# Another head and another order of matmuls in a two-layer kernel with gathered weights

### What is the reference?

```python
# x: (128, 32, 512); subjects, slots: (128,) indices into 32 and 24 table rows
w, b = weights[subjects], biases[subjects]            # (128, 32, 32), (128, 1, 32)
x = x + einsum('bct,bcd->bdt', x, w) + transpose(b, (0, 2, 1))
A, Bm = lora_As[slots], lora_Bs[slots]                # (128, 512, 16), (128, 16, 512)
base = einsum('bti,oi->bto', x, W) + b1               # W: (512, 512)
h = einsum('bti,bir->btr', x, A)
x = x + base + einsum('btr,bro->bto', h, Bm) * 2.0
```

### What was edited?

w0's table is no longer spread by a matmul: four transfers put it on the four groups of partitions, and DVE places the blocks of tiles 0 and 1 from it, adding the identity. b0's matmuls come first on TensorE, b1's after the first two `to_x2t`. A is no longer split as a table: for each tile ACT casts four matrices into `w_cat` and POOL subtracts to get their low parts. In the main loop TensorE computes the first half of tile t + 1 after `to_x2t` of tile t + 2 and ahead of h times B of tile t; `ht` and its parts have two buffers. The two index vectors are one transfer.

```diff
+        def a_place(part, t, j):
+            at = a_at[t % 2] + RANK * j
+            return w_cat[:, part, :, at:at + RANK]
+        def a_of(slot):
+            return a_raw[:, bass.ds(slot, 1), :].rearrange("p a (k r) -> p (a k) r", k=CHUNKS)
+        def block_place(t, j):
+            rows = slice(ROWS * j, ROWS * (j + 1))
+            return w_blk[t % 2][rows, rows].rearrange("p (a d) -> p a d", a=1)
+        def block_of(subject, j):
+            return s_all[ROWS * j:ROWS * (j + 1), bass.ds(subject, 1), :]
 ...
-            sp.dma_start(s_raw[:], w0).then_inc(s_in, 16)
-            sp.dma_start(index[:, 0, :], subj.rearrange("(a n) -> a n", a=1)).then_inc(subj_in, 16)
+            sp.dma_start(index[:], indices.rearrange("(a w) n -> a w n", a=1)).then_inc(index_in, 16)
+            for j in range(PER_TILE):
+                sp.dma_start(s_all[ROWS * j:ROWS * (j + 1), :, :].rearrange("p s d -> p (s d)"), w0).then_inc(s_in, 16)
             for k in range(CHUNKS):
                 sp.dma_start(w_raw[:, k, :], w1[k]).then_inc(w_in[k], 16)
-            sp.dma_start(index[:, 1, :], slot.rearrange("(a n) -> a n", a=1)).then_inc(slot_in, 16)
+            sp.dma_start(x_raw[1][:], x_tiles[1]).then_inc(x_in[1], 16)
             for n in range(PARTS):
                 sp.dma_start(a_raw[:, slots_of(n, PARTS), :],
 ...
-            def place_a(t):
+            def lo_of_a(t):
                 slots = four_of(1, t, mybir.EngineType.Pool)
-                if t >= 2:
-                    pool.wait_ge(h_done, t - 1)
+                pool.wait_ge(a_hi_done, t + 1)
                 for j in range(PER_TILE):
-                    at = a_at[t % 2] + RANK * j
-                    last = pool.tensor_copy(
-                        w_cat[:, :, :, at:at + RANK],
-                        a_all[:, bass.ds(slots[j], 1), :, :].rearrange("p a h (k r) -> p (a h) k r", k=CHUNKS))
-                last.then_inc(a_done, 1)
+                    last = pool.tensor_tensor(a_place(1, t, j), a_of(slots[j]), a_place(0, t, j).bitcast(fp32),
+                                              ALU.subtract)
+                last.then_inc(a_lo_done, 1)
 ...
-            pool.wait_ge(subj_in, 16)
-            pool.wait_ge(b0_done, 2)
-            place_b0(0)
-            place_b0(1)
-            for k in range(CHUNKS):
+            def add_identity(k):
                 diagonal = w_raw[:, k, P * k:P * (k + 1)]
                 pool.wait_ge(w_in[k], 16)
                 pool.tensor_tensor(diagonal, diagonal, ident[:], ALU.add).then_inc(w_summed, 1)
+            add_identity(0)
+            add_identity(1)
+            pool.wait_ge(index_in, 16)
+            pool.wait_ge(b0_done, 2)
+            place_b0(0)
+            add_identity(2)
+            add_identity(3)
+            place_b0(1)
+            pool.wait_ge(slot_of_in, 16 * PER_TILE)
+            pool.wait_ge(rank_done, 1)
+            pool.tensor_scalar(b_row_of[:], slot_of[:], float(RANK), rank_f[:, 0:1], ALU.mult, ALU.add).then_inc(row_of_done, 1)
             pool.wait_ge(row_of_done, 1)
-            for t in range(BS - 1):
-                gather_b(t)
-            for n in range(2):
-                slots = slots_of(n, PARTS)
-                pool.wait_ge(a_hi_done, n + 1)
-                pool.tensor_tensor(a_all[:, slots, 1, :], a_raw[:, slots, :], a_all[:, slots, 0, :].bitcast(fp32),
-                                   ALU.subtract).then_inc(a_lo_done[0], 1)
-            pool.wait_ge(slot_in, 16)
-            pool.wait_ge(a_hi_done, PARTS)
-            pool.wait_ge(a_lo_done[0], 2)
-            pool.wait_ge(a_lo_done[1], 2)
-            place_a(0)
+            gather_b(0)
+            lo_of_a(0)
+            gather_b(1)
+            lo_of_a(1)
             place_b0(2)
-            place_a(1)
+            gather_b(2)
             for t in range(TILES):
                 if t + 3 < TILES:
                     gather_b(t + 3)
                     place_b0(t + 3)
                 if t + 2 < TILES:
-                    place_a(t + 2)
+                    lo_of_a(t + 2)
 ...
             def place_w(t):
                 subjects = four_of(0, t, mybir.EngineType.Activation)
-                if t >= 2:
-                    act.wait_ge(x2t_made, t - 1)
+                act.wait_ge(x2t_made, t - 1)
                 for j in range(PER_TILE):
-                    rows = slice(ROWS * j, ROWS * (j + 1))
-                    last = act.copy(w_blk[t % 2][rows, rows].rearrange("p (a d) -> p a d", a=1),
-                                    s_all[rows, bass.ds(subjects[j], 1), :])
+                    last = act.copy(block_place(t, j), block_of(subjects[j], j))
                 last.then_inc(blk_done, 1)
+            def hi_of_a(t):
+                slots = four_of(1, t, mybir.EngineType.Activation)
+                if t >= 2:
+                    act.wait_ge(h_done, t - 1)
+                for j in range(PER_TILE):
+                    last = act.copy(a_place(0, t, j), a_of(slots[j]))
+                last.then_inc(a_hi_done, 1)
             def hi_of_w(k):
                 act.wait_ge(w_summed, k + 1)
                 act.copy(w_halves(0, k), w_raw[:, k, :].rearrange("p (a b) -> p a b", a=2)).then_inc(w_hi_done, 1)
-            def hi_of_a(n):
+            for n in range(2):
+                act.wait_ge(b0_spread, n + 1)
+                act.copy(b0_all[:, slots_of(n, 2), :].rearrange("p s d -> p (s d)"), b0_ps[n]).then_inc(b0_done, 1)
+            hi_of_w(0)
+            hi_of_w(1)
+            hi_of_w(2)
+            hi_of_x2t(0)
+            hi_of_w(3)
+            hi_of_x2t(1)
+            act.wait_ge(index_in, 16)
+            for n in range(PARTS):
                 act.wait_ge(a_in[n], 16)
-                act.copy(a_all[:, slots_of(n, PARTS), 0, :], a_raw[:, slots_of(n, PARTS), :]).then_inc(a_hi_done, 1)
-            act.wait_ge(b0_spread, 1)
-            act.copy(b0_all[:, slots_of(0, 2), :].rearrange("p s d -> p (s d)"), b0_ps[0]).then_inc(b0_done, 1)
-            act.wait_ge(subj_in, 16)
-            act.wait_ge(blocks_zeroed, 1)
-            act.wait_ge(s_done, 2)
-            place_w(0)
-            place_w(1)
-            for k in range(CHUNKS):
-                hi_of_w(k)
-            hi_of_x2t(0)
             hi_of_a(0)
-            hi_of_a(1)
             act.wait_ge(b1_spread, 1)
             act.copy(bias1[:], b1_ps[:]).then_inc(b1_done, 1)
-            hi_of_a(2)
-            hi_of_a(3)
-            hi_of_x2t(1)
-            place_w(2)
+            hi_of_a(1)
             act.wait_ge(lo_rows_done, 1)
             mid_of_b(0)
+            act.wait_ge(s_done, 1)
+            place_w(2)
             for t in range(TILES):
                 left = TILES - 1 - t
 ...
                     mid_of_b(t + 1)
                 if left >= 3:
                     place_w(t + 3)
+                if left >= 2:
+                    hi_of_a(t + 2)
                 act.wait_ge(ht_done, t + 1)
-                act.copy(ht_hi[:], ht[:]).then_inc(ht_hi_done, 1)
+                act.copy(ht_hi[t % 2][:], ht[t % 2][:]).then_inc(ht_hi_done, 1)
 ...
+            def place_first_w(t):
+                subjects = four_of(0, t, mybir.EngineType.DVE)
+                for j in range(PER_TILE):
+                    rows = slice(ROWS * j, ROWS * (j + 1))
+                    last = dve.tensor_tensor(block_place(t, j), block_of(subjects[j], j), eye4[rows, :, :], ALU.add)
+                last.then_inc(blk_done, 1)
+            dve.wait_ge(index_in, 16)
+            dve.wait_ge(blocks_zeroed, 1)
             dve.wait_ge(eye_done, 1)
-            for n in range(2):
-                dve.wait_ge(s_spread, n + 1)
-                dve.tensor_tensor(s_all[:, slots_of(n, 2), :], s_ps[n].rearrange("p (s d) -> p s d", s=SLOTS // 2),
-                                  eye4[:].to_broadcast([P, SLOTS // 2, ROWS]), ALU.add).then_inc(s_done, 1)
-            dve.wait_ge(b0_spread, 2)
-            dve.wait_ge(b0_done, 1)
-            dve.tensor_copy(b0_all[:, slots_of(1, 2), :].rearrange("p s d -> p (s d)"), b0_ps[1]).then_inc(b0_done, 1)
-            dve.wait_ge(slot_of_in, 16 * PER_TILE)
-            dve.wait_ge(rank_done, 1)
-            dve.tensor_scalar(b_row_of[:], slot_of[:], float(RANK), rank_f[:, 0:1], ALU.mult, ALU.add).then_inc(row_of_done, 1)
+            dve.wait_ge(s_in, 16 * PER_TILE)
+            place_first_w(0)
+            place_first_w(1)
 ...
+            lo_of_x2t(0)
             sum_x2t(1)
-            lo_of_x2t(0)
-            for n in range(2, 4):
-                slots = slots_of(n, PARTS)
-                dve.wait_ge(a_hi_done, n + 1)
-                dve.tensor_tensor(a_all[:, slots, 1, :], a_raw[:, slots, :], a_all[:, slots, 0, :].bitcast(fp32),
-                                  ALU.subtract).then_inc(a_lo_done[1], 1)
+            lo_of_x2t(1)
+            dve.wait_ge(blk_done, 2)
+            dve.tensor_tensor(s_all[:], s_all[:], eye4[:].to_broadcast([P, SLOTS, ROWS]), ALU.add).then_inc(s_done, 1)
+            parts_of_b(0)
```

(201 more changed lines are left out.)

### Where does the old version spend its time?

One profiled execution on the slowest core, in us unless ns is written; L12 is line 12 of the kernel. 1 busy time (PEld: TensorE's weight loads), 2 busy tenths in 40 slices (PEclk: granted clock), 3 DMA queues, 4 the chain that ended last, 5 costly groups with the idle time before them and its releaser, 6 DMA issues.

```text
span 174.9 us, 3990 instructions
## 1 busy us (share of the span) xinstructions
PE 159.7 (91%) x1162; PEld 153.0 (88%) x1162; DVE 119.7 (68%) x279; ACT 83.8 (48%) x236; POOL 104.5 (60%) x301
## 2 busy tenths in 40 slices
PE   0997419899999999999999999999999999999992
PEld 1337409799999999999999999999999999999991
DVE  3315971777777777777777777777777777777772
ACT  0355941555555555555555555555555555553310
POOL 1009858666677777776666666666666666663200
PEclk9999855999999999999999999999999999999999
DMA  6992411354555554554555655655547545332121
GB/s 157 339 354 85 136 44 52 125 154 169 169 177 173 170 167 175 169 182 178 186 180 182 184 180 180 181 185 180 176 124 195 179 170 185 116 98 82 46 89 60
DMA packets 13341, 27.67 MB, mean 158 GB/s; under 512 B 1892, under 2 KB 2150, under 8 KB 13320
## 3 DMA queue, kind: packets, MB, share of 16 engines
q1 hardware_dynamic: 10276, 18.49, 31.9%
q0 software_dynamic: 2560, 8.39, 15.7%
q10 hardware_dynamic: 484, 0.55, 1.1%
HBM read 19.03 MB, written 8.39 MB: 157 GB/s over the span
## 4 chain that ended last, share of the span: by engine, by line
PE 87%; DVE 4%; ACT 2%; DMA 2%; POOL 1%; issue 1%; POOLq 1%; DVEq 0%
PE out_ps L426 67%; PE x2t_ps L426 16%; PE out_ps L441 2%; PE out_ps L446 2%; DVE a_all L388 2%; DMA s_raw<-in_w 2%; ACT a_all L284 1%; DVE w_cat L355 1%; DVE x2t L364 1%; POOLq L134 1%; POOL bias L191 1%; POOL w_cat L201 0%; DVE b_all L348 0%; ACT w_cat L280 0%; ACT x2t_hi L260 0%
## 5 line engine op out<-in xcount | busy, mean ns | idle before, releaser
L426 PE MATMUL out_ps<-w_cat,x2t_hi 128*128 128x256 f32 (+1 forms) x512 | 93.7, 303 | 7.2 <-POOL w_cat L201 3.7
L426 PEld LDWEIGHTS out_ps<-w_cat,x2t_hi 128*128 128x128 f32 x512 | 78.6, 192 | 7.7 <-issue 7.7
L201 POOL CAST w_cat<-a_all 128x128 fp32r x128 | 46.2, 401 | 40.9 <-PE out_ps L426 38.8
L426 PE MATMUL out_ps<-w_cat,x2t_lo 128*128 128x256 f32 (+1 forms) x256 | 60.9, 299 | 0.0
L426 PEld LDWEIGHTS out_ps<-w_cat,x2t_lo 128*128 128x128 f32 x256 | 45.1, 192 | 0.0
L426 PE MATMUL x2t_ps<-w_blk,x_raw 128*128 128x128 f32 x256 | 35.9, 287 | 0.0
L426 PEld LDWEIGHTS x2t_ps<-w_blk,x_raw 128*128 128x128 f32 x256 | 34.4, 203 | 1.5 <-ACT w_blk L274 1.5
L209 POOL DMA_INDIRECT b_raw<-in_lora_b,b_row_of x32 | 32.0, 1000 | 5.4 <-issue 5.4
L399 DVE TENSOR_TENSOR h_m<-out_ps,h_mask 128x128 f32<-128x128 f32 x32 | 9.3, 292 | 35.9 <-PE out_ps L426 35.9
L260 ACT CAST x2t_hi<-x2t 128x512 fp32r<-128x512 f32 x32 | 19.9, 622 | 27.1 <-DVE x2t L364 26.3
L266 ACT ACTIVATE b_mid<-b_raw,lo_rows 128x512 fp32r<-128x512 f32 x32 | 23.2, 724 | 11.6 <-DVE b_t L376 11.6
(11 more groups left out here) (38 smaller groups left out, 66.3 us busy)
## 6 DMA issues: line engine op xcount, KB each, us to landing
out<-out_sb SPq DMA_DIRECT2D x31, 256.0 KB, 2.6
x_raw<-in_x SPq DMA_DIRECT2D x30, 256.0 KB, 3.1
w_raw<-in_w SPq DMA_DIRECT2D x4, 256.0 KB, 5.7
a_raw<-in_lora_a SPq DMA_DIRECT2D x4, 256.0 KB, 6.6
x_raw<-in_x ACTq DMA_DIRECT2D x2, 256.0 KB
b_raw<-in_lora_b,b_row_of POOLq DMA_INDIRECT x32, 3.3
out<-out_sb SPq DMA_DIRECT2D x2, 128.0 KB, 1.8
s_raw<-in_w SPq DMA_DIRECT2D x1, 128.0 KB, 3.1
```

The lines of the kernel that those rows point to most:

```text
L201: last = pool.tensor_copy(w_cat[:, :, :, at:at + RANK], a_all[:, bass.ds(slots[j], 1), :, :].rearrange("p a h (k r) -> p (a h) k r", k=CHU ...
L426: return pe.matmul(out_, left, right, start=start, stop=stop, skip_group_check=True)
```

### How long did it take before?

| | |
|---|---|
| median of 3 runs | 176.38 us (176.31 to 176.97) |
| the profiled execution | 176.44 us, span 174.9 us |
| PE busy | 159.7 us (91%) |
| DVE busy | 119.7 us (68%) |
| POOL busy | 104.5 us (60%) |
| ACT busy | 83.8 us (48%) |
| second half of tile 0 starts | 26.16 us |

### Faster or slower?

The kernel now needs 4.5% less time.

The changed kernel takes 168.73 us (median of 4 runs, 168.28 to 171.41) against 176.38 us (4 runs, 176.31 to 176.97): the ratio is 0.9551, with a 95% interval of 0.951 to 0.9591. It is faster by 7.65 us, where 12 were forecast. A run over 1.5% above the fastest of its kernel is left out of every ratio and, from here on, wherever two kernels are compared: of the changed kernel that is the run of 171.41 us, and the median of the other three is 168.37 us, 8.0 under before. The forecast's range ended at 168.5 us; the median of all four runs lies 0.2 above it, that of the three 0.1 inside. The span of the profiled execution went from 174.9 to 167.3 us.

A forecast was written before the change was run, and what follows sets the result against it. TensorE bounds the loop from about 33 us, POOL's placing of A the head before. Second half 0 10 us earlier, first half of tile 1 1.4, half clock about 1, less 0.5: 12 us, 176.4 to 164.4 us, range 161.5 to 168.5.

The forecast's parts named there:

- The loop keeps its 4.53 us per tile: Main loop: no matmul is added or removed there, so TensorE's 4.53 us per tile should stay.
- the strongest way to the other side: Steady loop: POOL's subtraction blocks DVE, 0.8 us per tile over 30 tiles, time 188 us; slower given 0.05.
- The second half of tile 0 starts near 16 us, 10 us earlier: Head: A's casts and subtractions end near 16 us, so this half starts at about 16 instead of 26.2.
- The end of the head comes forward with this start, less 0.5 us: Head: the 10 us of second half 0 carry into the sum; ACT's placing before h of tile 0 returns 0.5.
- A's last part lands by 12 us: Head, transfers: A's last part lands by 12 us, its queue having 0.4 MB more ahead of it.
- The first half of tile 1 is won, 1.4 us: Head: the first half of tile 1 is already done when second half 0 starts, 1.4 us at full clock.
- Part of the stretch at half clock is avoided: Head: part of TensorE's stretch at half clock is gained too, about 1 us.
- ACT gives back 0.5 by its added placing: Head: ACT has more placing to do before h of tile 0, which gives some 0.5 us back.

### Why was the prediction right in its direction and short in its size?

The main cause: the head became shorter and the loop stayed what it was. The second half of tile 0 starts at 20.59 us instead of 26.16, that of tile 1 at 26.32 instead of 32.48, and tile 1 has its first half (1.4 us) done by then: 6.16 + 1.4 = 7.6 us, the difference between the spans of 174.9 and 167.3 us. (Tile 1 then takes 0.26 us more than before, and the end of the kernel about 0.3 less.) All three parts are needed for this. With A split as a table again the kernel took 173.12 us, 4.8 more than the changed kernel, which stands at 168.37 us without its slowest run; with w0 spread over TensorE again 171.1, 2.7 more; with the old order of matmuls 171.46, 3.1 more. Together that is 10.6 us for a gain of 8.0, so the three overlap: the waits stand one behind another, and whichever is left takes back part of what the others won. No single part makes nearly all of it: the split of A, the largest, brought only about 3 us alone (173.61 against 176.67), and the two others without it 3.4. Neither of those two was tried alone.

Point by point:

- *The loop keeps its 4.53 us per tile.* Right. TensorE is busy for all of a 4.53 us stretch before and after, and from tile 3 to tile 30 the second halves start 4.53 us apart in both kernels. With the old order of matmuls the 40 us from 60 to 100 us held 320 matmuls, with the new order 321.
- *POOL's new subtractions might block DVE so far that each tile takes longer.* This was the strongest way to the other side, forecast with 0.8 us per tile. The slowing is there and hardly reached the path. DVE's busy time in a tile rose from 3.40 to 3.68 us, and POOL's from 3.10 to 3.63. With A placed as a table again DVE had 15.13 us in 20, which is 3.43 in a tile: so the rise comes with A's work for each tile, which is four subtractions on POOL and four casts on ACT. No run parts these two. The Trainium skill, "GPSIMD Engine Reference", section 8, says that POOL shares its SBUF interfaces with VectorE and contends with DVE instructions of two SBUF inputs; by that rule, the traces agree. DVE's subtraction for b_t, with two such inputs, went from a mean of 682 ns to 805, and its move out of PSUM stayed at 424 and 423 ns. TensorE waited for it once: in tile 1 DVE's subtraction for the low part of h took 0.94 us beside POOL's for A, where a later tile has 0.28, and that tile took 4.80 us, 0.27 over the rest.
- *The second half of tile 0 starts near 16 us, 10 us earlier.* This is the step that failed: it started at 20.59, 5.57 us earlier, and those 4.4 us are what the forecast of 12 has too much. The forecast counted A as ready at 16 us, and it was ready at 19.3. The chain of waits to it holds no work of TensorE: w1's first part landed at 8.6 us, and POOL, ACT and DVE then worked in turn on w1 and on x2 of tiles 0 and 1. ACT casts A only at 16.58, behind the high part of tile 1's x2, and POOL's four subtractions took 1.83 us, where the forecast elsewhere put them at about 0.3 each. TensorE in its turn was later than forecast. It was to begin the first half of tile 0 near 12.5 us and began it at 15.30. The first blocks of w0 stood at 8.6 us, not near 7, and x2t of two tiles and b1's matmuls took 2.0 to 2.1 us each, at half pace. The half pace is the smaller part of this: where TensorE was at full pace by then, in the kernel with one gather issued earlier, it began at 14.36, since w1's last low part stood only at 14.6. The first halves of tiles 0 and 1 then took 5.3 us, against 1.4 each at full pace.
- *The end of the head comes forward with this start, less 0.5 us.* That failed too. With the old order of matmuls the second half of tile 0 started at 19.48 us, with extra matmuls in TensorE's gaps at 19.94, and ht_hi of tile 0, the high part of its h, was still cast at 25.0 us. What set that was ACT's queue, where this cast stands behind the one that needs the gather of B for tile 1; POOL issued that gather at 19.43, after its subtractions, and it took 3.52 us. With the gather issued ahead of them the wait for ht_hi fell from 1.88 to 0.36 us and the kernel took 166.3 us, 2.1 less. Then A is next: the second half of tile 0 waited 1.28 us for it.
- *A's last part lands by 12 us, as its queue has 0.4 MB more ahead of it.* The queue had more than that: x of tile 1, 256 KB, moved into it ahead of A as well. The trace shows no wait for A's transfers, so this cost nothing.
- *The first half of tile 1 is won, 1.4 us.* Right. The old order costs more than this, 3.1 us (2.3 between the two profiles), because it leaves TensorE idle for 3.07 us at the wait for h, and the next eight matmuls then took 2.33 us instead of 1.34.
- *Part of the stretch at half clock is avoided, 1 us, and ACT gives back 0.5 by its added placing.* The difference came out, 0.59 us (from the second half of tile 0 to that of tile 1 it took 6.32 us before and 5.73 after), but by two larger terms. The second half and x2t took 3.06 us instead of 5.0, since TensorE reached full pace in the course of them; and TensorE then waited 1.88 us for ht_hi, behind the gather and not only behind ACT's placing. That the two leave about the forecast 0.5 is luck.
- TensorE's half pace earlier in the head does not hold the rest back. With eight extra matmuls in its gaps it reached full pace by 18.44 us, waited 2.72 us for ht_hi, was granted 0.68 on the mean in the stretch around that wait, did the next eight matmuls in 2.33 us, and the kernel took 170.37 us, 2.0 more.

### What carries over to other kernels?

Count a head by every engine's queue in order, not by the amount of work: here the waits that were left came from instructions that stood in their engine's queue behind one that they did not need (the gather of B for tile 1 behind the subtractions for tile 0, the cast of h of tile 0 behind the cast of the next B). When several waits follow one another, removing one shows little of its worth alone (about 3 us for A here, but 4.8 when it is put back), so judge parts by undoing each from the whole as well. Work that can run early, as a first half of the next tile, is worth more than its own length where it also keeps TensorE from falling idle (here 2.3 to 3.1 us for a length of 1.4).

### What did the runs show that was not expected?

The clock record alone does not tell the pace in the head. After the change the granted clock reads 1.00 from 14 to 22 us, but eight 128x256 matmuls took 2.08 us at 15.30 and 1.18 us at 28.89, and the eight fp32 ones of x2t 2.07 us at 8.68 and 1.05 at 22.60:

```profile
28.89 1.18 PE L448 MATMUL out_ps<-w_cat,x2t_hi 128*128 128x256 f32 x8
```

```profile
14.00:18.00 4.00, 4.00 (x14) 2.70 (x13) 3.32 (x5) 2.04 (x9) 1.84 (x2) 1.00 0.79 276
18.00:22.00 4.00, 4.00 (x22) 4.00 (x21) 1.11 (x2) 1.70 (x8) 3.83 (x11) 1.00 0.12 28
```

The Trainium skill, "TensorE: Matmul & The Clock Gate", Part 1, has the clock at one of two levels, 1.2 GHz and 2.4 GHz, and warns that the records of the gate have been unreliable; x2t's 2.07 against 1.05 us, a ratio of 1.97 under one recorded value, agrees with both.

When full pace comes differs between kernels whose heads are nearly the same: with only the gather of B for tile 1 and the subtractions of A for tile 0 exchanged on POOL, TensorE had it at 14.36 us (1.22 us for eight matmuls) in one profile and not yet at 18.02 (1.91 us) in the other. Whether the exchange or the one execution made that is not shown. The four runs of the first lie between 165.39 and 168.09 us, the seven of the kernel before beside them between 176.07 and 177.11. With the extra matmuls and with the old order TensorE's lower level came back behind its wait for ht_hi, as the eight matmuls of 2.33 us show. Whether that scatter of the times is the clock's alone was not measured.
